# One tile of every eighth group fetched by 128 single-row copies of SyncE and ScalarE

## The diff under test

Rounds 2 to 23 are worked in pairs, eight groups to a pair. In the last group of each pair (slot 3 of the odd round) GpSimd gathers six tiles and not seven, into a buffer of its own, `hsrc_rows`. The seventh tile comes by 128 copies of one row of 384 bytes, 80 issued by SyncE and 48 by ScalarE. Each takes its row number from a register; the registers are loaded up to 12 at once from a list that each engine brings into its own one-partition buffer at the start of the pair, and the numbers are declared to lie in range without a check at run time. The copies are spread over seven turns of SyncE (8, then 12 each) and six of ScalarE (8 each), each turn behind the engine's own work for one group. The loops of the four engines other than TensorE run over pairs, and the semaphore of the row numbers is split into one for even and one for odd rounds.

```diff
     FR = 2
     FG = 6
     NX = 3
+    RS = NS - 1
+    SP_TURNS = (8, 12, 12, 12, 12, 12, 12, 0)
+    ACT_TURNS = (8, 8, 8, 8, 8, 8, 0, 0)
+    SP_ROWS = sum(SP_TURNS)
+    ACT_ROWS = sum(ACT_TURNS)
+    assert SP_ROWS + ACT_ROWS == P
     late = [-(-(FG - s) // NS) for s in range(NS)]
     assert NS < FG <= FR * NS
...
     PIECES = 5
     LAG = 3
     EARLY = ROUNDS - LAG
+    PAIRED = ROUNDS - 1
+    assert LAG == FR + 1 and FR == 2 and PAIRED % 2 == 0 and PEELED == NS
     AJ = 8
     assert NM + P == P * (-(-N // P))
     assert 0 < NT <= P and NJ % 4 == 0 and NJ - 2 <= EARLY < NJ
...
         idx = [sb(f"idx{s}", [P, EG], I32) for s in range(NS)]
         hsrc = [sb(f"hsrc{s}", [P, EG * D]) for s in range(NS)]
         msg = [sb(f"msg{s}", [P, EG * D]) for s in range(NS)]
+        hsrc_rows = sb("hsrc_rows", [P, EG * D])
+        ix_sp = sb("ix_sp", [1, SP_ROWS * PG], I32)
+        ix_act = sb("ix_act", [1, ACT_ROWS * PG], I32)
         t_hsrc = sb("t_hsrc", [TE, D])
         t_msg = sb("t_msg", [TE, D])
...
         bases_ready = sem("bases_ready")
         h_tr = sem("h_tr")
         h_copied = sem("h_copied")
-        idx_in = sems("idx_in")
+        idx_even = sems("idx_even")
+        idx_odd = sems("idx_odd")
+        idx_in = [idx_even, idx_odd]
         idx_last = sems("idx_last")
         e_stats_done = sems("e_stats_done")
         e_var_done = sems("e_var_done")
...
         apart = sems("apart")
         multiplied = sems("multiplied")
         added = sems("added")
+        ix_sp_in = sem("ix_sp_in")
+        ix_act_in = sem("ix_act_in")
+        sp_rows_in = sem("sp_rows_in")
+        act_rows_in = sem("act_rows_in")
         wave_hi = sem("wave_hi")
         wave_rest = sem("wave_rest")
         wave_mid = sem("wave_mid")
...
                 return 16 * EG * (rnd + 1)
             return 16 * late[s] + 16 * PG * (rnd + 1)
+        def landed_in_pair(s, q, odd):
+            before = 16 * late[s] + 16 * PG * FR + (2 * PG - (s == RS)) * 8 * (q - FR)
+            return before + 16 * PG + (16 * (PG - (s == RS)) if odd else 0)
+        def row_numbers(engine, regs, ix, r0, rows):
+            engine.load(regs[0:rows], ix[0:1, :].rearrange("o (r j) -> o j r", j=PG)[:, PG - 1, r0:r0 + rows])
+            return [engine.snap(reg, min_val=0, max_val=N - 1) for reg in regs[0:rows]]
         block = ctx.enter_context(nc.Block())
         @block.sync
         def _(sp):
-            def load_idx(g, s, rnd):
+            def load_idx(g, s, rnd, odd):
                 if rnd is not FIRST:
                     sp.wait_ge(summed[s], rnd)
-                sp.dma_start(idx[s][:, 0:PG], src_main[:, bass.ds(g, 1), :]).then_inc(idx_in[s], 16)
+                sp.dma_start(idx[s][:, 0:PG], src_main[:, bass.ds(g, 1), :]).then_inc(idx_in[odd][s], 16)
                 if isinstance(g, int) and g < FG:
                     sp.dma_start(idx[s][:, PG:EG], src_last[:, g, :]).then_inc(idx_last[s], 16)
...
             def load_part(s, rnd):
                 sp.wait_ge(summed[s], rnd)
-                sp.dma_start(idx[s][:, 0:RT], src_part).then_inc(idx_in[s], 16)
+                sp.dma_start(idx[s][:, 0:RT], src_part).then_inc(idx_odd[s], 16)
                 sp.wait_ge(multiplied[s], rnd)
                 for j0, j1 in last_steps:
                     sp.dma_start(msg[s][:, j0 * D:j1 * D], e_part[:, j0 * D:j1 * D]).then_inc(attr_in[s], 16)
-            def load_group(g, s, rnd):
-                load_idx(g, s, rnd)
+            def load_group(g, s, rnd, odd, listed=None):
+                load_idx(g, s, rnd, odd)
                 if not isinstance(g, int) or g >= FG:
                     load_src_all(g, s)
+                if listed is not None:
+                    sp.wait_ge(ix_sp_in, listed)
                 load_attr(g, s, rnd)
             def store_block(j, ready):
...
                 sp.dma_start(out[NM:N, :], out_t[0:NT, :]).then_inc(out_stored, 16)
             for s in range(2):
-                load_idx(s, s, FIRST)
+                load_idx(s, s, FIRST, 0)
             sp.dma_start(xk[0:WHOLE, 0:TA * D], x_rows[0:WHOLE, 0:TA * D]).then_inc(half_in[0], 16)
             sp.dma_start(xk[WHOLE:P - 1, 0:TA * D], x_rows[WHOLE:P - 1, 0:TA * D]).then_inc(half_in[0], 16)
             sp.dma_start(xk[P - 1:P, 0:TA * D], x_end[:, 0:TA * D]).then_inc(half_in[0], 16)
             for s in range(2, NS):
-                load_idx(s, s, FIRST)
+                load_idx(s, s, FIRST, 0)
             for s in range(NS):
                 load_attr(s, s, FIRST)
             sp.dma_start(t_msg[:, :], edge_attr[E1:E, :]).then_inc(t_attr_in, 16)
...
                 sp.wait_ge(h_done, b + 1)
                 sp.dma_start(h_table[:, k0 * D:k1 * D], hk[:, k0 * D:k1 * D]).then_inc(h_stored, 16)
-            for g in range(NS, (FR + 1) * NS):
-                load_group(g, g % NS, g // NS)
-            sp.wait_ge(xh_done, 1)
-            sp.dma_start(xh_table, xk[:, :]).then_inc(xh_stored, 16)
-            sp.wait_ge(xh_stored, 16)
-            sp.dma_start(xm, xh_main).then_inc(xh_in, 16)
-            sp.dma_start(xt[0:NT, :], xh_rows[NM:N, :]).then_inc(xh_in, 16)
-            with sp.Fori(FR + 1, LAG + 1) as i:
+            for g in range(NS, FR * NS + RS):
+                load_group(g, g % NS, g // NS, g // NS % 2)
+            def copy_rows(n):
+                p0 = sum(SP_TURNS[:n])
+                if SP_TURNS[n] > 0:
+                    for r, row in enumerate(row_numbers(sp, sp_regs, ix_sp, p0, SP_TURNS[n])):
+                        sp.dma_start(hsrc_rows[p0 + r:p0 + r + 1, (PG - 1) * D:PG * D], h_rows[bass.ds(row, 1), :]
+                                     ).then_inc(sp_rows_in, 16)
+            def move_xh():
+                sp.wait_ge(xh_done, 1)
+                sp.dma_start(xh_table, xk[:, :]).then_inc(xh_stored, 16)
+                sp.wait_ge(xh_stored, 16)
+                sp.dma_start(xm, xh_main).then_inc(xh_in, 16)
+                sp.dma_start(xt[0:NT, :], xh_rows[NM:N, :]).then_inc(xh_in, 16)
+            def load_pair(q):
+                sp.dma_start(ix_sp[:, :], src_groups[bass.ds(q * NS + (NS + RS), 1), 0:SP_ROWS * PG]
+                             ).then_inc(ix_sp_in, 16)
+                load_group(q * NS + RS, RS, q, 0, q * 8)
+                copy_rows(0)
+                if q is FR:
+                    move_xh()
                 for s in range(NS):
-                    load_group(i * NS + s, s, i)
-            with sp.Fori(LAG + 1, ROUNDS) as i:
-                for s in range(NS):
-                    load_group(i * NS + s, s, i)
-                store_block(i - (LAG + 1), i - LAG)
+                    load_group(q * NS + (NS + s), s, q + 1, 1)
+                    copy_rows(1 + s)
+                if q is not FR:
+                    store_block(q - LAG, q - (LAG - 1))
+                for s in range(RS):
+                    load_group(q * NS + (2 * NS + s), s, q + 2, 0)
+                    copy_rows(1 + NS + s)
+                store_block(q - (LAG - 1), q - (LAG - 2))
+            sp_regs = [sp.alloc_register(f"sp_row{r}") for r in range(max(SP_TURNS))]
+            sp.wait_ge(h_stored, 32)
+            load_pair(FR)
+            with sp.Fori(FR + 2, PAIRED, 2) as q:
+                load_pair(q)
+            load_group(PAIRED * NS + RS, RS, PAIRED, 0)
             for s in range(PEELED - 1):
-                load_group(ROUNDS * NS + s, s, ROUNDS)
+                load_group(ROUNDS * NS + s, s, ROUNDS, 1)
             load_part(PEELED - 1, ROUNDS)
             sp.wait_ge(bases_ready, 1)
             is_outside = sp.value_load(outside[0:1, 0:1], min_val=0, max_val=1)
...
             for s in range(NX):
-                pool.wait_ge(idx_in[s], 16)
+                pool.wait_ge(idx_even[s], 16)
                 pool.wait_ge(idx_last[s], 16)
                 for j in range(EG):
                     nc.gpsimd.indirect_dma_start(
...
             pool.wait_ge(tail_in, 32)
             for g in range(NX, FR * NS):
                 s, rnd = g % NS, g // NS
-                pool.wait_ge(idx_in[s], 16 * (rnd + 1))
+                pool.wait_ge(idx_in[rnd % 2][s], 16 * (rnd // 2 + 1))
                 if g < FG:
                     pool.wait_ge(idx_last[s], 16 * (rnd + 1))
                 gather(idx[s], hsrc[s], gathered[s], range(EG if g < FG else PG))
...
                         out=t_hsrc[:, :], out_offset=None, in_=h_rows,
                         in_offset=bass.IndirectOffsetOnAxis(ap=tail_src[:, 0:1], axis=0),
                     ).then_inc(t_gathered, 16)
-            with pool.Fori(16 * (FR + 1), 16 * (ROUNDS + 1), 16) as arrived:
+            with pool.Fori(16 * (FR // 2 + 1), 16 * (PAIRED // 2 + 1), 16) as arrived:
                 for s in range(NS):
                     pool.wait_ge(h_stored, 32)
-                    pool.wait_ge(idx_in[s], arrived)
+                    pool.wait_ge(idx_even[s], arrived)
                     gather(idx[s], hsrc[s], gathered[s], range(PG))
```

(95 more changed lines are left out.)

## What the kernel has to compute

```python
h = jnp.maximum(_layernorm(x, axis=-1), 0.0)
msg = jax.nn.relu(h[src] + edge_attr)
aggr = jax.ops.segment_sum(msg, dst, num_segments=x.shape[0])
y = h + aggr
y = jax.nn.relu(y @ W1 + b1) @ W2 + b2
out = x + (h + jax.nn.relu(y))
```

## The kernel as it stood

| | |
|---|---|
| time, median of 3 runs | 959.53 us (959.0 to 963.02) |
| profiled execution, its own time | 956.88 us |
| span of the profile | 954.9 us |
| GpSimd busy | 712.1 us, 75% |
| TensorE matmul busy | 808.7 us, 85% |
| VectorE busy | 626.5 us, 66% |
| ScalarE busy | 420.5 us, 44% |
| DMA | 91575 packets, 96.39 MB, mean 101 GB/s |

### One profiled run, no edit

The page is one execution under the profiler, slowest core; times in us unless marked ns, Lnnn a source line. Parts: engine busy times, 40 slices in busy tenths (PEclk is TensorE's granted clock), DMA queues, the critical chain, the costliest instruction groups (busy, mean ns, idle before and its releaser), DMA issues.

```text
span 954.9 us, 20123 instructions
## 1 busy us (share of the span) xinstructions
PE 808.7 (85%) x6623; PEld 646.4 (68%) x6623; DVE 626.5 (66%) x1266; ACT 420.5 (44%) x1108; POOL 712.1 (75%) x744
## 2 busy tenths in 40 slices
PE   0245989999989999899899899999998998988984
PEld 0134778777777777777777777777776776777773
DVE  6867967676666666666766666676666667666751
ACT  3885344444344344434443443344344344434432
POOL 6788777777777777777777777777777777777773
PEclk9965999999999999999999999999999999999996
DMA  8423484434443344344334433443443344344321
GB/s 213 139 68 89 146 242 99 102 90 90 101 101 85 95 102 97 85 100 97 90 94 97 101 85 94 101 101 80 100 101 83 97 101 95 86 100 102 84 70 32
DMA packets 91575, 96.39 MB, mean 101 GB/s; under 512 B 47084, under 2 KB 65902, under 8 KB 90917
## 3 DMA queue, kind: packets, MB, share of 16 engines
q1 hardware_dynamic: 67470, 58.48, 22.2%
q0 software_dynamic: 23488, 36.08, 18.5%
q10 hardware_dynamic: 598, 1.60, 0.6%
HBM read 88.87 MB, written 7.22 MB: 101 GB/s over the span
## 4 chain that ended last, share of the span: by engine, by line
POOL 69%; issue 25%; DVE 2%; DMA 1%; ACT 1%; POOLq 1%; PE 1%; ACTq 0%; DVEq 0%
POOL hsrc L435 69%; DVE stats L691 1%; DMA dst_row<-dst 1%; DMA h_rows<-hk 0%; ACT hk L522 0%; ACT hk L518 0%; POOLq L463 0%; DMA hsrc<-h_rows,idx 0%; PE tr_ps L1063 0%; DVE hk L673 0%; DVE hk L675 0%; POOLq L102 0%; DVE base L681 0%; POOLq L466 0%; DVE top L682 0%
## 5 line engine op out<-in xcount | busy, mean ns | idle before, releaser
L435 POOL DMA_INDIRECT hsrc<-h_rows,idx x709 | 686.5, 968 | 218.0 <-issue 215.9
L1044 PE MATMUL row_ps<-table,choose 128*128 128x288 bf16 x4753 | 607.0, 288 | 23.3 <-DVE choose L763 23.3
L1044 PEld LDWEIGHTS row_ps<-table,choose 128*128 128x128 bf16 x4753 | 461.5, 99 | 149.4 <-DVE choose L763 21.3
L763 DVE TENSOR_TENSOR choose<-col_ids,const_ps 128x3200 bf16<-128x3200 bf16 x194 | 338.8, 1784 | 8.1 <-PE row_ps L1044 2.4
L538 ACT ACTIVATE msg<-msg 128x768 f32<-128x768 f32 x103 | 86.8, 843 | 498.9 <-DVE msg L802 496.7
L802 DVE TENSOR_TENSOR msg<-msg,hsrc 128x192 f32<-128x192 f32 x400 | 117.8, 355 | 266.0 <-DMA hsrc<-h_rows,idx 265.6
L1016 PE MATMUL win_ps<-pick,msg 128*96 128x80 f32 x1660 | 167.8, 256 | 68.6 <-ACT msg L538 65.0
L1016 PEld LDWEIGHTS win_ps<-pick,msg 128*96 128x96 f32 x1660 | 155.9, 170 | 93.1 <-issue 90.1
L529 ACT ACTIVATE pick<-node_id,less_rel 128x80 f32<-128x80 f32 x830 | 218.9, 346 | 0.0
L533 ACT ACTIVATE pick<-pick 128x640 f32<-128x640 f32 x104 | 76.5, 736 | 3.3
L774 DVE TENSOR_REDUCE hsrc<-row_ps 128x96 f32<-128x288 f32 x97 | 43.7, 451 | 0.0
(11 more groups left out here) (105 smaller groups left out, 148.5 us busy)
## 6 DMA issues: line engine op xcount, KB each, us to landing
msg<-edge_attr SPq DMA_DIRECT2D x103, 336.0 KB
hsrc<-h_rows,idx POOLq DMA_INDIRECT x709, 2.5
src_all<-src SPq DMA_DIRECT2D x97, 64.0 KB, 3.0
msg<-edge_attr SPq DMA_DIRECT2D x103, 48.0 KB
xh_rows<-xk SPq DMA_DIRECT2D x1, 2352.0 KB, 10.1
xk<-xh_rows SPq DMA_DIRECT2D x1, 2304.0 KB
out<-hk SPq DMA_DIRECT2D x24, 96.0 KB
idx<-src SPq DMA_DIRECT2D x103, 3.5 KB
```

Source lines behind the costliest of these rows:

```text
L435: nc.gpsimd.indirect_dma_start(out=hsrc_s[:, j * D:(j + 1) * D], out_offset=None, in_=h_rows, in_offset=bass.IndirectOffsetOnAxis(ap=idx_s ...
L763: nc.vector.tensor_tensor(choose[:, k0:k1, :], col_ids[:, k0:k1, :], src_ps.unsqueeze(1).broadcast_to([P, k1 - k0, P]), ALU.is_equal).then ...
L1044: last = nc.tensor.matmul(row_ps[s % 2][:, 0:PARTS * D], choose[:, k, :], table[:, k, :, :].rearrange("p c d -> p (c d)"), start=(k == 0), ...
```

## Timing with the edit

The kernel now needs 5.9% more time.

| | before | after |
|---|---|---|
| time, median | 959.26 us | 1015.77 us (1015.3 to 1017.66, 4 runs) |
| ratio | | 1.0586 (95% interval 1.0569 to 1.0603) |
| span of the profile | 954.9 us | 1013.4 us |
| GpSimd busy | 712.1 us | 702.0 us |
| TensorE matmul busy | 808.7 us | 805.3 us |

The account below looks back on a forecast made before the run. GpSimd's gathers were taken to bound the kernel, with TensorE next and the row copies almost wholly off the path. 959.5 - 13.7 for eleven gathers + 1.2 for small packets gave 947 us, range 943 to 965.

Parts of the forecast that it names:

- GpSimd sets the pace in the kernel before, and a gather is worth 1.247 us: GpSimd's gathers, 8.73 us per group, set the pace; eleven fewer at 1.247 us take 13.7 us off the chain.
- SyncE's 58 us for eight groups: On SyncE, 80 row copies and its own 32 at 0.52 us cost 58 us of 68.6, so they fit.
- one way to a slower kernel: A SyncE row costing 0.70 us makes eight groups 72.6 us and the kernel about 990 us; slower overall had chance 0.24.
- The lag of single turns is covered: On SyncE, single turns that lag cost nothing, as row numbers are loaded almost three groups ahead.
- ScalarE fits: ScalarE has 4.7 us left a group; eight copies take 4.2 us, leaving 0.5 us for the register load.
- The small packets: On the DMA engines, more small packets may cost 1 to 2 us over the span; 1.2 us entered the sum.

Follow-up runs that it names:

- the ceiling: The changed kernel with pairs and six-tile gathers kept but no row copied and no register loaded, timed beside the kernel before: 945.31 us, ratio 0.9865.

## Afterwards

### Why the prediction was wrong

The prediction said 947 us, faster; it was 1015.8 us against 959.3.

**The main cause.** SyncE works through its instructions one after another, and one turn with twelve row copies costs it 10.0 to 10.3 us, where the gathers of a group last 8.6 to 8.7: four loads of its own 2.1 us, one load of twelve registers from the on-chip memory 2.67 us, twelve copies at 0.41 us 4.9 us, and small register work. A pair of eight groups lasted 75.1 us, where eight groups had lasted 70.0, and 11 x 5.1 us is the 56 us lost. In those 75.1 us SyncE waited for other engines for 1.7 us and worked for 73.4. Taking only the register loads out (registers loaded once, all 128 copies still issued) gave 948.5 us; taking out all but one copy of each of SyncE's turns (its seven loads kept) gave 944.7 us; with SyncE's copies and loads out and ScalarE's kept it was 946.2 us; with ScalarE's out and SyncE's kept it was 1040.3 us. So either part of SyncE's new work fits in alone, and their sum doesn't.

**GpSimd sets the pace in the kernel before, and a gather is worth 1.247 us: right.** Eleven gathers fewer were reckoned at 13.7 us. With the eleven gathers and all copies left out the kernel took 945.3 us against 958.0, so 12.7 us.

**SyncE's 58 us for eight groups: the step that failed.** The forecast put 80 copies and SyncE's own 32 loads at 0.52 us each, the distance of two plain loads in the trace before, and so had 58 us of the 68.6 us that the gathers of eight groups would last. It was 73.4 us. A copy was in fact cheaper, 0.41 us. What was left out first of all is the load of the registers: nothing was put down for it on SyncE, and it measured 1.9 + 6 x 2.67 = 17.9 us a pair, more than half of the 33 us that the copies took. With these two put right the forecast's sum is 80 x 0.41 + 17.9 + 16.6 = 67.3 us, still 1.3 us inside the 68.6. The remaining 6 us had no term either: two stores of an output block and the load of the list of row numbers, 2.0 us, and about 4 us of register work around the loads and copies (the latter is what is left over, an estimate). The forecast did name one way to a slower kernel: a row at 0.70 us, register load and address arithmetic included, SyncE at 72.6 us and the kernel at 990 us. Measured, (73.4 - 16.6) / 80 = 0.71 us a row, so that way had the mechanism and the size; the forecast gave 0.24 to a slower kernel. The 990 us fell short of 1015.8 mostly because SyncE's waits come on top of its work.

**"The lag of single turns is covered": wrong as well.** The loads of row numbers do run almost three groups ahead, but that slack helps once and not in every pair, when SyncE's own work is longer than the pair should be. There is also a ring: the store of the output block at the end of a pair waits for the group that uses the copied rows, so SyncE's turns up to the last copy (70.9 us) and 4.2 us of landing, addition and store follow one another. Most of these 4.2 us SyncE fills with loads of its own and the store; it waits there for at most 0.9 us. The ring and everything else SyncE waits for are 1.7 us of a pair, at most 19 us over eleven pairs (an estimate); the rest of the loss stays without them. Whether a second buffer and a later store would win that back was not tried.

**ScalarE fits: right, by less than it looked.** The forecast gave its copies 4.2 us and left 0.5 us for the register load. Eight copies took 3.2 us and the load 1.9 us, more than the 4.7 us that were thought free, and still a turn lasts 8.4 us of 8.6. ScalarE's 48 copies alone moved the time by 0.9 us over the ceiling.

**The small packets: right in kind.** 1.2 us was allowed for them. All 128 copies with registers loaded once stood 3.2 us above the kernel with no copies; which engine pays this was not separated.

**What the profile could have said.** The kernel before has a load of registers in its loop, on VectorE, one register at a time from the on-chip memory (duration ns minimum/median/maximum):

```profile
L810 DVEq TENSOR_LOAD <-bases x104: 298/305/922, 54.8 to 944.2; - x104
```

That row doesn't say whether 0.305 us is the price of a load or of a register. By the first reading SyncE's seven loads of a pair are 2.1 us, and with the forecast's 58 us make 60, inside the budget of 68.6; by the second its 80 registers are 24.4 us and make 82, outside. So the term that was put at nothing could have been bounded, and the bounds lie on either side of the budget (both are estimates from this row). The Trainium skill decides between them: "Runtime: NRT & Kernel Launch", section "Instruction fetch mechanics", puts such a load at about 200 ns per register even in bulk. The trace agrees for loads from the on-chip memory, with 0.2 us for each further register (1.9 us for eight, 2.67 us for twelve). As an estimate by that page, 80 registers would be 16 us a pair; with the forecast's 58 us that makes 74 us, past the budget. The Trainium skill also says, in "DMA: Bandwidth & Descriptors", section "Issuing engines are not separate DMA queues", that issuing from several engines saves only the sequencer's time, usually small beside the DMA. Here it is not small: the last copy of a pair, of 384 bytes, took 1.51 us from the issue to the landing, but copies are in flight together, while SyncE's 0.63 us for each (copy and share of the register load) add up and set the pace.

### What to carry to other kernels

When work moves to an engine that looks idle, add up its turn instruction by instruction, register loads and address work included, and compare the sum with the period of the loop, not each term with the idle time. One indirect gather brings 128 rows in 1.25 us of GpSimd; 128 copies with row numbers from registers cost 128 x 0.63 = 81 us of sequencer time to save that. Afterwards look at what the engine waits for: SyncE waited 11.4 us of 500 in the kernel that lost, and 106 us of 500 with the register loads taken out. An engine whose busy time counts none of its issuing and register work can set the pace without showing in the busy shares.

### What the runs showed of the hardware that was not expected

- A load of registers from the on-chip memory takes 1.9 us for eight and 2.67 us for twelve on SyncE, and 1.9 us for eight on ScalarE; one register alone took 0.305 us on VectorE. So reading many at once saves little.
- The issue of a one-row copy with an address from a register takes 0.41 us, less than the 0.52 us between two loads of whole tiles.
- SyncE can halt at its loop's branch and behind it. With ScalarE's copies left out it stood for 3.54 us at the end of a pair, and with 72 rows on SyncE for 2.90 us there and for 1.54 us inside the next pair's first load; the code-loading queue moved 64 and 66 packets against 21 in the kernel with all copies, which has no such halt (0.9 us from the store to the next pair's first load). The first kernel was 24.5 us slower than with all copies, the second 31.5 us slower than its turns alone would have it. The Trainium skill, in "Runtime: NRT & Kernel Launch", section "Instruction fetch mechanics", says that a taken branch whose target is outside the loaded window must first fetch it. The packet counts fit that; that the place of the loop in memory decides it is argued, not shown.
- TensorE's clock fell after VectorE's wait. After 9.50 us of idle before the window products its granted clock from 575.1 to 578.0 us was 0.50, its 1.2 GHz level, and sixteen window products took 2.82 us where they took 1.51 in other groups. SyncE's waits for window products are 6.8 us of 500, 1.0 us of a pair, so no more than about 11 us of the loss can come back through them (an estimate). The low clock is a consequence of the wait: with the register loads alone taken out the mean clock was 0.958, against 0.916 after and 0.963 before.
